# Copying the q and k projections out of PSUM before they are squared and scaled, in a fused attention and mixture-of-experts layer

### What is the reference?

```python
q = (x @ Wq.T).reshape(b, n, H, DH).transpose(0, 2, 1, 3)
kv = x @ Wkv.T
...
q = _l2norm(q) * q_scale
k = _l2norm(k) * k_scale
...
sim = jnp.einsum('bhnid,bhnjd->bhnij', qb * SCALE, kw)
sim = jnp.where(mask, sim, jnp.finfo(sim.dtype).min)
attn = jax.nn.softmax(sim, axis=-1)
o = jnp.einsum('bhnij,bhnjd->bhnid', attn, vw).reshape(b, H, n, DH)
gates = jax.nn.sigmoid(jnp.einsum('bnd,hd->bhn', x, Wg) + bg[None, :, None])
o = o * gates[..., None]
...
return o @ Wo.T
...
x = _layernorm(x + attention(x)); x = _layernorm(x + experts(x))
```

### What was edited?

ScalarE copies each projected q or k from its bank into `qkn` and squares it from there; VectorE scales `qkn` in place, and TensorE's right to write the bank again now hangs on the copy (`sq_s`, which counts two for each projection) and not on the scaling. ScalarE's copy waits until the transpose before has read `qkn`. VectorE's order in a step is new: both low parts of the heads come together, the four mask operations of group 1 all come before the second scaling, and the transpose is an operation of its own (`turn_blocks`). ScalarE does the third square after the second group of exponentials, and each exponential waits for its own head's mask operation alone. After the loop the slot table is fetched ahead of the first stores, one tile earlier (`SLOT_Q`), and the gathers, stores and scatters of the expert stage are issued at other tiles.

```diff
-        SLOT_Q = S1 - 3
+        SLOT_Q = S1 - 4
...
+            for q in range(2):
+                load(q, q)
             sp.dma_start(sh_raw[:, :, :], w13T[E, :, :].rearrange("(c p) n -> p c n", p=P)).then_inc(sh_in, 16)
-            for q in range(3):
-                load(q, q)
+            load(2, 2)
...
                 pool.wait_ge(*taken(k, k0))
+                if k0 >= 4:
+                    pool.wait_ge(*stored(k - 4, k0 - 4))
...
             table_constants()
-            z_store(0, 0)
             scatter_records(NG - 1, range(G))
-            z_store(1, 1)
...
+            slot_table()
+            z_store(0, 0)
+            z_store(1, 1)
...
-                if kind(q0 + 4) == "ex" and q0 + 4 > S1 + 1:
+                if kind(q0 + 4) == "ex":
                     gather(q + 4, q0 + 4)
-                if q0 >= 4 and q0 - 2 < S1:
-                    z_store(q0 - 2, q0 - 2)
-                if q0 + 3 == S1:
-                    for i in x2_out:
-                        pool.wait_ge(i, 32 * NT // 2)
-                    gather(q + 3, q0 + 3)
-                    gather(q + 4, q0 + 4)
-                if q0 == 6:
-                    slot_table()
-                if kind(q0 - 1) == "ex":
+                if q0 - 1 < S1:
+                    z_store(q0 - 1, q0 - 1)
+                if q0 == S1 + 2:
+                    scatter_results(q - 2, q0 - 2)
+                if kind(q0 - 1) == "ex" and q0 > S1 + 1:
                     scatter_results(q - 1, q0 - 1)
...
-                act.activation(sq[:, :], b[:, :], ACT.Square).then_inc(sq_s, 1)
+                if not (isinstance(s, int) and s == 0 and j < 2):
+                    act.wait_ge(tq_s, 2 * s + j // 2)
+                act.activation(qkn[:, j % 2, :], b[:, :], ACT.Copy).then_inc(sq_s, 1)
+                act.wait_ge(sq_s, 8 * s + 2 * j + 1)
+                act.activation(sq[:, :], qkn[:, j % 2, :], ACT.Square).then_inc(sq_s, 1)
...
             def exps(u, g):
-                act.wait_ge(masked, 8 * u + 4 * g + 4)
                 for h in range(g * HPG, (g + 1) * HPG):
+                    act.wait_ge(masked, 8 * u + h + 1)
...
                     squares(s, 1, 4 * s + 1)
-                    squares(s, 2, 4 * s + 2)
                 if attn_on:
                     exps(u, 1)
                 if not first:
+                    squares(s, 2, 4 * s + 2)
                     squares(s, 3, 4 * s + 3)
...
                 if name in ("q1", "k1") and not first:
-                    pe.wait_ge(scaled, 4 * s + PROJ_QK.index(name) - 1)
+                    pe.wait_ge(sq_s, 8 * s + 2 * PROJ_QK.index(name) - 3)
                 if name in ("v0", "v1") and not first:
-                    pe.wait_ge(scaled, 4 * s + 3 + int(name[1]))
+                    pe.wait_ge(sq_s, 8 * s + 5 + 2 * int(name[1]))
...
-                b = FIRST_BANK[PROJ_QK[j]] if isinstance(s, int) and s == 0 else psA[j % 2]
                 dve.tensor_tensor(qkn[:, j % 2, :].rearrange("p (h d) -> p h d", d=P),
-                                  b[:, :].rearrange("p (h d) -> p h d", d=P),
+                                  qkn[:, j % 2, :].rearrange("p (h d) -> p h d", d=P),
                                   rnorm[:, :].unsqueeze(2).to_broadcast([P, HPG, P]), ALU.mult).then_inc(scaled, 1)
-                if j % 2:
-                    dve.wait_ge(scaled, n + 1)
-                    if attn_on or j >= 2:
-                        settled(dve)
-                        dve.wait_ge(tq_out, 32 * s + 16 * (j // 2))
-                    dve.transpose(tq[:, :, :, :].rearrange("p b n c -> p n b c"),
-                                  qkn[:, :, :].rearrange("p j (h b c) -> p (j h) b c", b=B, c=R)).then_inc(tq_s, 1)
+
+            def turn_blocks(s, g, attn_on):
+
+                dve.wait_ge(scaled, 4 * s + 2 * g + 2)
+                if attn_on or g:
+                    settled(dve)
+                    dve.wait_ge(tq_out, 32 * s + 16 * g)
+                dve.transpose(tq[:, :, :, :].rearrange("p b n c -> p n b c"),
+                              qkn[:, :, :].rearrange("p j (h b c) -> p (j h) b c", b=B, c=R)).then_inc(tq_s, 1)
...
                 scale(s, 0, attn_on)
                 if attn_on:
                     heads_low(u, 0, u_first)
+                    heads_low(u, 1, u_first)
...
                     mask_max(u, 0, 1 - par, u_first)
-                    heads_low(u, 1, u_first)
                 if out_on:
                     finish_rows(w, par, j)
                 sums(s, 1)
                 if attn_on:
                     gate_scale(u, 0, u_first)
-                    mask_max(u, 1, 1 - par, u_first, (0,))
+                    mask_max(u, 1, 1 - par, u_first)
                 scale(s, 1, attn_on)
-                if attn_on:
-                    mask_max(u, 1, 1 - par, u_first, (1,))
+                turn_blocks(s, 0, attn_on)
                 sums(s, 2)
-                scale(s, 2, attn_on)
                 if attn_on:
                     gate_scale(u, 1, u_first)
+                scale(s, 2, attn_on)
                 sums(s, 3)
                 scale(s, 3, attn_on)
+                turn_blocks(s, 1, attn_on)
...
-                if kind(q0 + 4) == "ex" and q0 + 4 > S1 + 1:
-                    gather_index(q + 4, q0 + 4)
-                if q0 + 3 == S1:
+                if q0 + 4 == S1:
                     dve.wait_ge(idx_s, 1)
-                    gather_index(q + 3, q0 + 3)
+                if kind(q0 + 4) == "ex":
                     gather_index(q + 4, q0 + 4)
```

More of the change, by code:

```diff
@@ L1283, in project @@
                     if isinstance(s, int) and s == 1:
-                        pe.wait_ge(scaled, 1)
+                        pe.wait_ge(sq_s, 1)
                 if name == "k0":
@@ L1288, in project @@
                     if isinstance(s, int) and s == 1:
-                        pe.wait_ge(scaled, 2)
+                        pe.wait_ge(sq_s, 3)
                     if s_out:
@@ L1335, in scores @@
                     pe.wait_ge(kv_clear, 2)
-                    pe.wait_ge(scaled, 4)
+                    pe.wait_ge(sq_s, 7)
                 for b in range(2):
@@ L1534, in sums @@
                 n = 4 * s + j
-                dve.wait_ge(sq_s, n + 1)
+                dve.wait_ge(sq_s, 2 * n + 2)
                 if not first:
@@ L1629, in first_tile @@
                 scale(0, 0, False)
+                scale(0, 1, False)
+                turn_blocks(0, 0, False)
                 sums(0, 2)
-                scale(0, 1, False)
                 weight_low(4)
@@ L1636, in first_tile @@
                 scale(0, 3, False)
+                turn_blocks(0, 1, False)
                 add_gate(0, 0, True, True)
```

### What did one profiled run look like?

The page is one execution under the profiler, slowest core; times in us unless marked ns, Lnnn a source line. Parts: engine busy times, 40 slices in busy tenths (PEclk is TensorE's granted clock), DMA queues, the critical chain, the costliest instruction groups (busy, mean ns, idle before and its releaser), DMA issues.

```text
span 1606.8 us, 32103 instructions
## 1 busy us (share of the span) xinstructions
PE 1527.2 (95%) x9138; PEld 1325.0 (82%) x9139; DVE 983.4 (61%) x2563; ACT 760.9 (47%) x1690; POOL 762.6 (47%) x701
## 2 busy tenths in 40 slices
PE   7799999999999999999999999989899999999997
PEld 5688888888888888888888888878678888888886
DVE  5556665666566666666566665657655555555476
ACT  4444444444444444444444444446555555555454
POOL 3343444354453544445444444353255555555376
PEclk9899999999999999999999999999999999999999
DMA  7433333233323333233323333259688888888995
GB/s 280 155 99 105 113 105 104 86 122 100 118 85 106 113 103 102 86 123 100 112 89 110 112 105 98 91 164 263 131 215 215 223 218 218 223 215 214 273 368 199
DMA packets 147042, 243.41 MB, mean 151 GB/s; under 512 B 16862, under 2 KB 66526, under 8 KB 146416
## 3 DMA queue, kind: packets, MB, share of 16 engines
q1 hardware_dynamic: 125440, 201.89, 38.9%
q0 software_dynamic: 20064, 40.86, 13.5%
q10 hardware_dynamic: 1488, 0.04, 0.1%
HBM read 161.59 MB, written 90.58 MB: 157 GB/s over the span
## 4 chain that ended last, share of the span: by engine, by line
PE 51%; issue 21%; POOL 7%; DMA 7%; ACT 6%; DVE 5%; SPq 1%; POOLq 0%; ACTq 0%; DVEq 0%
PE bank L1308 16%; PE bank L1231 14%; PE bank L1372 7%; PE bank L1259 6%; PE bank L1395 3%; PE bank L1207 2%; POOL rnorm L774 2%; POOL kTl L789 2%; ACT qkT L987 2%; ACT kTh L993 2%; PE bank L1359 2%; DVE qkn L1551 2%; POOL pp L780 1%; PE bank L1242 1%; DMA qk_d<-tq 1%
## 5 line engine op out<-in xcount | busy, mean ns | idle before, releaser
L1308 PE MATMUL bank<-wh,xh 128*128 128x512 f32 (+2 forms) x896 | 340.0, 379 | 36.1 <-DVE qkn L1551 34.7
L1308 PE MATMUL bank<-wl,xh 128*128 128x512 f32 (+2 forms) x896 | 328.1, 366 | 0.0
L1308 PE MATMUL bank<-wh,xl 128*128 128x512 f32 (+2 forms) x896 | 327.6, 366 | 0.0
L774 POOL TENSOR_TENSOR rnorm<-ssmax,nhalf 128x4 f32<-128x4 f32 x128 | 131.8, 1030 | 406.9 <-DVE ssmax L1543 401.6
L1308 PEld LDWEIGHTS bank<-wh,xh 128*128 128x128 f32 x896 | 170.6, 190 | 80.3 <-DVE qkn L1551 55.2
L999 ACT ACTIVATE pp<-pp,neg_mx 128x256 f32<-128x256 f32 x256 | 127.2, 498 | 195.3 <-DVE neg_mx L1581 195.3
L1308 PEld LDWEIGHTS bank<-wh,xl 128*128 128x128 f32 x896 | 170.2, 190 | 28.7
L1308 PEld LDWEIGHTS bank<-wl,xh 128*128 128x128 f32 x896 | 170.6, 190 | 21.4
L1551 DVE TENSOR_TENSOR qkn<-bank,rnorm 128x512 f32<-128x512 f32 x128 | 88.5, 691 | 112.7 <-POOL rnorm L774 112.6
L1014 ACT ACTIVATE oh<-bank 128x512 fp32r<-128x512 f32 x64 | 38.3, 599 | 243.3 <-PE bank L1372 243.3
L1538 DVE TENSOR_REDUCE ssum<-sq 128x4 f32<-128x512 f32 x128 | 87.6, 684 | 100.2 <-ACT sq L975 96.5
(11 more groups left out here) (225 smaller groups left out, 3772.0 us busy)
## 6 DMA issues: line engine op xcount, KB each, us to landing
w_raw<-in_w2T SPq DMA_DIRECT2D x71, 512.0 KB
qk_d<-tq SPq DMA_DIRECT2D x64, 512.0 KB, 2.6
qkT<-qk_d SPq DMA_DIRECT2D x256, 128.0 KB, 2.9
eo_d<-zero_d SPq DMA_DIRECT2D x36, 256.0 KB, 3.0
xt<-in_xT SPq DMA_DIRECT2D x33, 256.0 KB, 3.2
xr<-in_x SPq DMA_DIRECT2D x32, 256.0 KB, 2.7
x_d<-xr SPq DMA_DIRECT2D x32, 256.0 KB, 2.1
eo_d<-xr SPq DMA_DIRECT2D x32, 256.0 KB, 2.3
```

The source lines that it names most:

```text
L774: pool.tensor_tensor(rnorm[:, :], ssmax[:, :], nhalf[:, :], ALU.pow).then_inc(rn_s, 1)
L1308: mm = pe.matmul(b[:, 0:n], a[:, par, c, :], wt[:, c, cols], start=(c == 0 and k == 0), stop=(c == DC - 1 and k == 2))
```

### What were the times without the change?

| | |
|---|---|
| time before, median of 3 runs | 1605.72 us (1605.27 to 1608.08) |
| the profiled execution | 1608.55 us, span 1606.8 us |
| granted TensorE clock, mean | 0.989 |
| busy: TensorE, VectorE, ScalarE, GpSimd | 95%, 61%, 47%, 47% |
| TensorE busy from 1140 to 1240 us (end of the loop, first shared tiles) | 96.17 us, granted clock 0.97 |
| TensorE busy from 1240 to 1480 us | 240.00 us |
| one sum of squares on VectorE (L1538) | 684 ns |
| one square on ScalarE (L975) | 587 ns |

### What happened to the run time?

Slower: a run takes 5.4% more time than it did.

| | before | after |
|---|---|---|
| median of four runs | 1606.9 us | 1693.49 us |
| ratio, 95% interval | | 1.0537 (1.0519 to 1.0555) |
| span of the profiled execution | 1606.8 us | 1690.3 us |
| first token transposes after the loop | 1075.8 us | 1154.2 us |

The kernel became 5.4% slower. Of the 83.5 us by which the span grew, 78.4 us lie ahead of the first token transposes, nearly all in the loop; the stages behind it took 531.0 us and take 536.1 us.

The account below looks back on a forecast made before the run. TensorE was taken to bound the attention loop; removed waits less the new wait keep 0.6 to 1.2 us a tile, 0.85 times 31 is 26 us, later stage nothing: 1580 us expected, between 1563 and 1598.

Parts of the forecast that it names:

- the term for VectorE's scaling of q and k: Attention loop: scaling named only as what empties the bank until now; no new length given for it after the change.
- The two waits for the scaling: TensorE, each tile: 0.29 us before second k projection, 0.94 before first v; both should go, 1.23 us a tile.
- The chain to the probability copies: Loop, from VectorE's first transpose through copies, squares, sum and pT copies: ends near 627.0, where it ended at 626.1.
- a new wait of 0 to 0.7 us before the value matmuls: TensorE, each tile: this new wait offsets part of the gain, so 0.6 to 1.2 us a tile is kept.
- The strongest way to the other side: ScalarE and VectorE chain meets GpSimd contention, 1.5 us later; value wait 2 us, about 1622 us; slower 0.08.
- The orders: Loop: VectorE's first transpose comes some 0.68 us later, behind two more mask operations; copy of second q waits for it.
- The later stage: After the loop: table and gathers come earlier; TensorE idles only 3.8 us between 1140 and 1240 us, so nothing added.

### Why was the prediction wrong?

**The step that failed** is the term for VectorE's scaling of q and k. The prediction moved its input from PSUM to SBUF and left its length as it was, about 0.69 us, without a reason: a longer scaling never stood in its sum. It measured 1.65 us, 0.96 us more, four times a tile, and the kernel took 1693.49 us where 1580 were expected. Main cause: with both operands in SBUF the scaling stands still while GpSimd works, and GpSimd begins its next operation at the moment it releases the scaling. In the changed kernel with nothing but the factors moved to PSUM, the scaling took 692 ns and the kernel 1590.05 us instead of 1693.49; with the operands left in SBUF but GpSimd held back until the scaling was done, 692 ns and 1617.71 us. So 103 us hang on this one operand, more than the whole loss of 87 us.

The Trainium skill's page "SBUF — State Buffer", section "Who interferes with whom", states this rule: "A DVE instruction with two SBUF inputs contends with a GpSimd instruction that reads SBUF". Its section "Summary: rules for kernel authors" adds that of such a pair the one issued second is blocked until the first has finished. The traces agree: the held scalings ended 0.54 to 0.55 us after GpSimd's operation, and one with a PSUM operand ran its 0.69 us inside GpSimd's 1.90.

**The trace of the kernel before already showed it**, in the same step that the prediction read. There is a subtraction on VectorE with two SBUF operands (L1569), beside GpSimd's key subtraction and alone:

```profile
608.50 1.28 POOL L789 TENSOR_TENSOR kTl<-qkT,kTh 128x512 fp32r<-128x512 f32 x1
608.76 0.69 DVE L1551 TENSOR_TENSOR qkn<-bank,rnorm 128x512 f32<-128x512 f32 x1 [1.37 <-POOL rnorm L774]
609.37 0.97 DVE L1569 TENSOR_TENSOR qTl<-qkT,qTh 128x512 fp32r<-128x512 f32 x1
...
614.83 0.69 DVE L1569 TENSOR_TENSOR qTl<-qkT,qTh 128x512 fp32r<-128x512 f32 x1
```

The third row ends at 610.34, 0.56 us after GpSimd's operation (609.78); the second, from PSUM, takes 0.69 us beside the same operation.

**The two waits for the scaling**, 0.29 us ahead of the second k projection and 0.94 us ahead of the first v projection, were both to go. This was half right. The one ahead of the second k projection went. The one ahead of the first v projection stayed at about 1.05 us, now for the copy of the second q, which waits for VectorE's transpose, which waits for the held scaling. With the factors in PSUM it went too (1.0 us in all from 70 to 1000 us).

**The chain to the probability copies**, from ScalarE's first copy of a step over VectorE's first transpose and two more copies and squares, was to end after 21.1 us (627.0 less 605.87; its terms alone add up to 626.7). It was to leave a new wait of 0 to 0.7 us before the value matmuls. The sum had TensorE ready for the values from 626.3 on instead of 628.2, 1.9 us earlier, which is more than the 1.23 to 1.5 us that it counted as waits. In the changed kernel the chain ended after 23.4 us (605.43 less 582.02). With the factors in PSUM the chain ended after 21.2 us (589.95 less 568.74), and the new wait was 0.58 us. So the rest of that chain held. That this kernel comes within 10 us of the 1580 us forecast is luck for the most part: the forecast put the gain on the copy, and the new orders without any copy are faster still, as said below.

**The strongest way to the other side** that the prediction gave did name contention with GpSimd, but priced it without a row: a chain later by 1.5 us, a wait of 2 us before the values, and 1622 us. The held chain is 2.2 us later (23.4 against 21.2), and it held up TensorE in more places than the one named: 1.05 us ahead of the first v projection, 0.59 us before the first values, and before the second values 0.72 us for the low part of the output, which stands behind the last scaling and transpose on VectorE. The low parts of the heads, which also have two SBUF operands and follow the first scaling, took 1172 ns on average, against 871 before and 783 with the factors in PSUM. A step grew from 32.80 to about 35.1 us (35.05 between two first copies).

**The orders were priced at a loss and are a gain.** The prediction counted only that the transpose comes 0.68 us later, behind two more mask operations; that each exponential waits for its own head alone stood at nothing in it. The kernel before with only the new orders of VectorE and ScalarE took 1568.32 us, 39 us less than without them. Three ScalarE rows of a step, before and then with the new orders alone:

```profile
605.87 0.60 ACT L975 ACTIVATE sq<-bank 128x512 f32<-128x512 f32 x1 [1.74 <-PE bank L1308]
...
614.95 0.51 ACT L999 ACTIVATE pp<-pp,neg_mx 128x256 f32<-128x256 f32 x1 [4.69 <-DVE neg_mx L1581]
...
616.93 0.58 ACT L975 ACTIVATE sq<-bank 128x512 f32<-128x512 f32 x1
```

```profile
586.73 0.60 ACT L975 ACTIVATE sq<-bank 128x512 f32<-128x512 f32 x1 [1.74 <-PE bank L1308]
...
594.78 0.51 ACT L999 ACTIVATE pp<-pp,neg_mx 128x256 f32<-128x256 f32 x1 [3.65 <-DVE neg_mx L1583]
...
596.77 0.57 ACT L975 ACTIVATE sq<-bank 128x512 f32<-128x512 f32 x1
```

The exponentials began 8.05 us after the step's first square instead of 9.08, and the second square behind them came as much earlier. So the second scaling started after 13.5 us and not after 13.8, in spite of the masks put before it, and the third, which releases the first v projection, after 17.6 and not after 18.7. TensorE's waits for the scaling fell from 32.1 to 5.5 us between 70 and 1000 us. Which of the new orders gives most was not tried.

**The later stage** was put at nothing. Behind the first token transposes it cost about 5 us (531.0 to 536.1 us). TensorE's wait at the entry, after and then before:

```profile
PE bank L1235 <- POOL sh13l L841: 8.6, 1, 8.6
```

```profile
PE bank L1207 <- DMA bx<-x_d: 4.2, 1, 4.2
```

With two token loads put ahead of the shared weights the tokens are in time, but the weights' low part comes late, and the wait doubles (read from the traces; the load order was not tried by itself). The wait for tokens stood just ahead of the first transposes, so its 4.2 us are counted with the loop, and the wait for weights stands just behind them. All three measured kernels that have the new later stage had that wait (7.8 to 11.8 us). The earlier slot table brought little: TensorE's wait for it went from 5.1 to 4.3 us.

Summed up from medians: the orders alone give 39 us; the copy, without its collision, and the new later stage together take 22 us (1568.32 to 1590.05); the collision takes 103 us. In the profiled executions of those two kernels, of which the second lies 5 us above its median, 10.8 of 26.9 us lie behind the first token transposes (528.0 to 538.8 us). What the copy costs by itself, with the factors in PSUM and the old stage, was not tried; no run shows that it gains anything.

### What carries over to other kernels?

When a change moves an operand of a VectorE operation from PSUM to SBUF, look in the timeline at what GpSimd does in the same moment, and take the length from a row with the same operand places beside the same neighbour, not from the old row. Here an operation with two SBUF operands was released by GpSimd, which went straight on to its next one, so the two met every time. Keeping one operand in PSUM (the copy of the small one took 0.16 us) or letting GpSimd wait ended that. Where a change has several parts, price each by itself: here the reordering alone was worth 39 us, in a change that lost 87.

### What did the runs show of the hardware?

A held VectorE operation of 128x512 finished 0.54 to 0.56 us after GpSimd's, less than the 0.69 us it takes alone; no run shows why. GpSimd paid less in return: the split of x that began while a held scaling still ran took 1.61 us instead of 1.28. Even a cast of 0.61 us on GpSimd held a scaling (1.08 us). A 128x4 maximum on VectorE with a constant, which takes 0.17 us, took 1.29 us beside GpSimd's normalisation in the kernel before (626.23 to 627.52; GpSimd's ended at 627.49).
